# Front of a retention and mixture-of-experts kernel reordered, W1's first half moved between values and state product, scores in four 32 by 128 tiles

### What does this kernel compute?

```python
def _retention(x, Wq, Wk, Wv, Wg, Wo, gn_s, gn_b, Dm, cos, sin):
    Q = _rotate((x @ Wq).reshape(B, S, H, DH), cos, sin)
    K = _rotate((x @ Wk).reshape(B, S, H, DH), cos, -sin)
    V = (x @ Wv).reshape(B, S, H, DH)
    att = jnp.einsum('bnhd,bmhd->bhnm', Q, K) * Dm
    Y = jnp.einsum('bhnm,bmhd->bnhd', att, V)
    mu = Y.mean(-1, keepdims=True)
    var = Y.var(-1, keepdims=True)
    Y = (Y - mu) * jax.lax.rsqrt(var + EPS)
    Y = Y.reshape(B, S, D) * gn_s + gn_b
    G = jax.nn.swish(x @ Wg)
    return G * Y @ Wo
...
for i in range(L):
    Yr = _retention(_layer_norm(X, ln_scale, ln_bias), Wq[i], Wk[i], Wv[i], Wg[i], Wo[i],
                    gn_scale[i], gn_bias[i], Dm, cos, sin) + X
    X = jax.nn.gelu(_layer_norm(Yr, ln_scale, ln_bias) @ W1[i]) @ W2[i] + Yr
...
# the experts, on the normalised input xf of N = 4096 rows
scores = jax.nn.softmax(xf @ wg, axis=-1)
top1 = jnp.argmax(scores, axis=-1)
slot = jnp.where(valid, top1 * capacity + rank, trash)
h = jax.nn.gelu(jnp.einsum('ecd,edf->ecf', eb, W1) + b1[:, None, :], approximate=False)
y = jnp.einsum('ecf,efd->ecd', h, W2) + b2[:, None, :]
out_flat = jnp.where(valid[:, None], gathered, 0.0) * combine_w[:, None]
...
x = x + retention_layers(xn) + experts(xn)
```

### What does the change do?

- `scores`: the two key halves `m` of a block, two matmuls of 32 by 64 weights at column positions 0 and 64, become one matmul of 32 by 128 weights; 32 matmuls in a step instead of 64, with the same data.
- W1's first half moves from behind `earlier` to between `values` and `earlier`. The output bank of `values` and `earlier` (bank 3) now stands in the table of bank uses.
- Front: in steps -1 and 2, and in step -1 on ScalarE, the gate's rows, logits and copies and `ranks` come behind the projections or the transposes of q and k; one sum takes bank 3 instead of 1 in steps 0 to 2; ScalarE runs one Identity activation of a single column ahead of its first step.

```diff
--- before.py
+++ after.py
@@ -249,16 +249,17 @@
             sems(n, GC) for n in ("scores_psum", "probs_ready", "qkv_psum", "qkv_read", "qk_ready"))
         merged, summed, slot_ready = (sem(n) for n in ("merged", "summed", "slot_ready"))
 
-        ALWAYS, EARLY, LATE = range(-1, STEPS + 3), range(-1, RANKS_AT + 1), range(RANKS_AT + 1, STEPS + 3)
+        ALWAYS, EARLY, MID, LATE = (range(-1, STEPS + 3), range(-1, 0), range(0, RANKS_AT + 1),
+                                    range(RANKS_AT + 1, STEPS + 3))
         BANK_USES = [
             ("var", 1, -1, vare_ready, ALWAYS), ("wo", 7, -2, attn_added, ALWAYS), ("w2", 4, -3, ffn_added, ALWAYS),
             ("t1", 0, 1, xT_ready, ALWAYS), ("s0", 2, 0, probs_ready[0], ALWAYS), ("s1", 5, 0, probs_ready[1], ALWAYS),
             ("s2", 6, 0, probs_ready[2], ALWAYS), ("s3", 7, 0, probs_ready[3], ALWAYS), ("v", 0, 1, v_ready, ALWAYS),
             ("p0", 1, 1, qkv_read[0], ALWAYS), ("p1", 2, 1, qkv_read[1], ALWAYS), ("g", 5, 1, gate_ready, ALWAYS),
             ("p2", 6, 1, qkv_read[2], ALWAYS), ("p3", 7, 1, qkv_read[3], ALWAYS), ("t2", 0, -2, x2T_ready, ALWAYS),
-            ("w1a", 1, -2, ha_ready, ALWAYS), ("w1b", 5, -2, hb_ready, ALWAYS), ("rt", 7, -1, z1_ready, ALWAYS),
+            ("y", 3, 0, y_ready, ALWAYS), ("w1a", 1, -2, ha_ready, ALWAYS), ("w1b", 5, -2, hb_ready, ALWAYS), ("rt", 7, -1, z1_ready, ALWAYS),
             ("tq", 2, 1, q_ready, ALWAYS), ("tk", 0, 1, kT_ready, ALWAYS), ("kv0", 6, 1, kv_read, ALWAYS),
-            ("kv1 early", 1, 1, kv_read, EARLY), ("kv1", 4, 1, kv_read, LATE),
+            ("kv1 early", 1, 1, kv_read, EARLY), ("kv1 mid", 3, 1, kv_read, MID), ("kv1", 4, 1, kv_read, LATE),
         ]
         PLACE = {use[0]: i for i, use in enumerate(BANK_USES)}
 
@@ -297,7 +298,7 @@
             return (2 * k, 2 * k + 1) if k < DOUBLE else (k + DOUBLE,)
 
         def odd_sums(t):
-            return "kv1 early" if t in EARLY else "kv1"
+            return "kv1 early" if t in EARLY else "kv1 mid" if t in MID else "kv1"
 
         def run_steps(step, experts):
             for t in range(-1, STEPS + 3):
@@ -423,8 +424,8 @@
             def gate_rows(t, g):
 
                 pe.wait_ge(xn_ready, g + 1)
-                if g in (2, 5):
-                    need(pe, y_ready, t)
+                if g == 5:
+                    pe.wait_ge(kv_read, t + 1)
                 elif g in (4, 7):
                     pe.wait_ge(v_ready, t + 2)
                 for j in range(GC):
@@ -487,9 +488,8 @@
 
             def experts():
 
-                for b in (0, 1, 2, 4, 5, 6, 7):
+                for b in range(8):
                     pe.wait_ge(*last_use(b, 0, EXPERTS_AT))
-                pe.wait_ge(y_ready, EXPERTS_AT)
                 run_experts(expert)
                 for s in (e_y_ready[1], e_ha_ready[FB - 1], e_hb_ready[FB - 1]):
                     pe.wait_ge(s, E)
@@ -512,13 +512,12 @@
             def scores():
 
                 for i in range(SUBS):
-                    for m in range(2):
-                        for r in range(4):
-                            rows = cols(r, 32)
-                            last = pe.matmul(place(f"s{r}")[cols(m, HP), cols(i, HP)], kT[rows, i, m], qT[rows, cols(i, HP)],
-                                             start=True, stop=True, tile_position=(32 * r, HP * m))
-                            if i == SUBS - 1 and m == 1:
-                                last.then_inc(scores_psum[r], 1)
+                    for r in range(4):
+                        rows = cols(r, 32)
+                        last = pe.matmul(place(f"s{r}")[:, cols(i, HP)], kT[rows, i].rearrange("p m n -> p (m n)"),
+                                         qT[rows, cols(i, HP)], start=True, stop=True, tile_position=(32 * r, 0))
+                        if i == SUBS - 1:
+                            last.then_inc(scores_psum[r], 1)
 
             def values(par):
 
@@ -603,15 +602,13 @@
                     else:
                         pe.wait_ge(xhat_ready, n(0))
                     transposes("t1", lambda j: xhat[:, j, :], t1_psum)
-                if t == RANKS_AT:
-                    ranks()
                 if sa:
                     pe.wait_ge(kT_ready, n(0))
                     pe.wait_ge(q_ready, n(0))
                     for r in range(4):
                         free(f"s{r}", t)
                     scores()
-                if gated:
+                if len(gated) == 3:
                     gate_rows(t, gated[0])
                 if sp_:
                     if t in (-1, NG - 1):
@@ -635,9 +632,10 @@
                 if sp_:
                     project(t, 2)
                     project(t, 3)
+                if t == RANKS_AT:
+                    ranks()
                 if len(gated) == 2:
-                    gate_logits(gated[0])
-                    gate_rows(t, gated[1])
+                    gate_rows(t, gated[0])
                 if len(gated) == 3:
                     gate_logits(gated[1])
                     gate_rows(t, gated[2])
@@ -648,18 +646,20 @@
                     pe.wait_ge(x2hat_ready, n(-2))
                     transposes("t2", lambda j: xhat2[:, j, :], t2_psum)
                 if sa:
-                    need(pe, y_ready, n(-1))
+                    free("y", t)
                     pe.wait_ge(vpair_ready, n(0))
                     pe.wait_ge(probs_ready[3], n(0))
                     values(par).then_inc(av_done, 1)
+                if sf:
+                    free("w1a", t)
+                    pe.wait_ge(x2T_ready, n(-2))
+                    mm(place("w1a")[:, :], w1_all[:, layer_of(t - 2), 0:P], x2T[:, :]).then_inc(w1a_psum, 1)
+                if sa:
                     pe.wait_ge(scanned, n(0))
                     earlier().then_inc(inter_done, 1)
                 if len(gated) == 3:
                     gate_logits(gated[2])
                 if sf:
-                    free("w1a", t)
-                    pe.wait_ge(x2T_ready, n(-2))
-                    mm(place("w1a")[:, :], w1_all[:, layer_of(t - 2), 0:P], x2T[:, :]).then_inc(w1a_psum, 1)
                     free("w1b", t)
                     mm(place("w1b")[:, :], w1_all[:, layer_of(t - 2), P:2 * P], x2T[:, :]).then_inc(w1b_psum, 1)
                 if sg and t < STEPS:
@@ -672,12 +672,15 @@
                     free("tk", t)
                     transposes("tk", lambda j: qk[:, j, P:2 * P], tk_psum)
                     if len(gated) == 2:
-                        gate_logits(gated[1])
+                        gate_logits(gated[0])
+                        gate_rows(t, gated[1])
                     free("kv0", t)
                     pe.wait_ge(v_ready, n(1))
                     sums(t, 0)
                     free(odd_sums(t), t)
                     sums(t, 1).then_inc(kv_psum, 1)
+                    if len(gated) == 2:
+                        gate_logits(gated[1])
 
             run_steps(step, experts)
 
@@ -744,6 +747,9 @@
                 act.copy(rstdx[:, :].rearrange("p (h d) -> p h d", d=DH),
                          rstd[:, :].unsqueeze(2).to_broadcast([P, GC * H, DH])).then_inc(rstdx_ready, 1)
 
+            act.wait_ge(cleared, 1)
+            act.activation(tanhT[:, 0:1], power[:, 0:1], ACT.Identity)
+
             def step(t, par, n):
                 sp_, sa, sg, sf, sh = stages(t)
                 gated = GATED.get(t, ())
@@ -771,8 +777,8 @@
                     act.wait_ge(g_psum, n(1))
                     need(act, gate_ready, n(0))
                     act.activation(tanhT[:, :], place("g")[:, :], ACT.Tanh, scale=0.5).then_inc(tanh_ready, 1)
-                if gated:
-                    gate_copy(gated[-1])
+                if len(gated) == 3:
+                    gate_copy(gated[2])
                 if sf:
                     act.wait_ge(t2_psum, n(-2))
                     need(act, w1b_psum, n(-3))
@@ -786,6 +792,9 @@
                     act.wait_ge(v_ready, n(1))
                     need(act, av_done, n(-1))
                     pair_heads(1 - par)
+                    if t == -1:
+                        apply1(t, n)
+                        gate_copy(gated[0])
                 if sa:
                     act.wait_ge(inter_done, n(0))
                     need(act, zT_ready, n(-2))
@@ -810,7 +819,9 @@
                         last = act.activation(kT[:, :, m, :], place("tk")[:, :].rearrange("p (i n) -> p i n", n=HP),
                                               ACT.Copy, scale=cst[:, HEADMASK + m:HEADMASK + m + 1])
                     last.then_inc(kT_ready, 1)
-                if t + 2 < STEPS:
+                if t == -1:
+                    gate_copy(gated[1])
+                elif t + 2 < STEPS:
                     apply1(t, n)
                 if t == RANKS_AT - 1:
                     act.wait_ge(g_shifted, 1)
```

### What did one profiled run look like?

The page is one execution under the profiler, slowest core; times in us unless marked ns, Lnnn a source line. Parts: engine busy times, 40 slices in busy tenths (PEclk is TensorE's granted clock), DMA queues, the critical chain, the costliest instruction groups (busy, mean ns, idle before and its releaser), DMA issues.

```text
span 680.7 us, 32960 instructions
## 1 busy us (share of the span) xinstructions
PE 613.3 (90%) x14236; PEld 499.0 (73%) x14236; DVE 476.4 (70%) x1522; ACT 414.3 (61%) x841; POOL 431.4 (63%) x420
## 2 busy tenths in 40 slices
PE   3678889997999998998998998999999999999755
PEld 3556678885777777886886887887887887878633
DVE  5879868897111116887887887887887888887641
ACT  2455757777424233876776776777677777777322
POOL 4662487876001116888788888887887887786530
PEclk9699999999999999999999999999999999999966
DMA  9930011002225220000000000000000000000001
GB/s 274 372 117 4 11 34 31 26 24 61 94 77 147 77 72 21 13 12 11 11 12 12 12 11 15 12 8 8 8 7 8 8 8 24 24 23 23 18 17 31
DMA packets 27200, 30.21 MB, mean 44 GB/s; under 512 B 3112, under 2 KB 21808, under 8 KB 26800
## 3 DMA queue, kind: packets, MB, share of 16 engines
q1 hardware_dynamic: 23696, 21.28, 10.0%
q0 software_dynamic: 3072, 6.82, 3.3%
q10 hardware_dynamic: 288, 0.01, 0.0%
HBM read 18.65 MB, written 9.45 MB: 41 GB/s over the span
## 4 chain that ended last, share of the span: by engine, by line
PE 40%; POOL 9%; issue 7%; DVE 4%; ACT 1%; POOLq 0%; DMA 0%; DVEq 0%; ACTq 0%
PE bank L417 21%; PE bank L412 6%; POOL rstd L1105 5%; PE bank L518 4%; PE bank L537 3%; PE bank L527 3%; POOL rs L1105 2%; PE bank L545 2%; POOL rows_now L1146 1%; ACT xhat L713 1%; PE bank L577 1%; DVE rc L833 1%; DVE probs L833 1%; DVE stats L871 1%; DVE rs_ L833 1%
## 5 line engine op out<-in xcount | busy, mean ns | idle before, releaser
L1105 POOL TENSOR_TENSOR rstd<-vare,power 128x16 f32<-128x16 f32 x64 | 186.6, 2917 | 46.4 <-DVE vare L1023 44.2
L417 PE MATMUL bank<-wqkv_all,xT 128*128 128x256 f32 (+1 forms) x512 | 99.2, 337 | 3.3 <-issue 3.3
L713 ACT ACTIVATE xhat<-res,nmr,rs 128x128 f32<-128x128 f32 x224 | 92.0, 485 | 12.9 <-POOL nmr L1123 12.9
L1105 POOL TENSOR_TENSOR rs<-ve,power 128x4 f32<-128x4 f32 x72 | 74.0, 1029 | 39.0 <-DVE ve L880 32.2
L833 DVE TENSOR_TENSOR probs<-bank,cst 128x512 f32<-128x512 f32 x128 | 79.4, 682 | 24.0 <-PE bank L518 23.9
L417 PEld LDWEIGHTS bank<-wqkv_all,xT 128*128 128x128 f32 x512 | 76.3, 195 | 24.3 <-issue 18.8
L1172 POOL TENSOR_TENSOR qk<-rc,rs_ 128x256 f32<-128x256 f32 x100 | 71.1, 731 | 19.3 <-DVE rs_ L833 19.3
L417 PE MATMUL bank<-x2T,w_all 128*128 128x512 f32 x128 | 67.2, 648 | 2.3 <-ACT x2T L779 1.9
L417 PE MATMUL bank<-w_all,hT 128*128 128x128 f32 x512 | 65.6, 284 | 0.8 <-ACT hT L800 0.8
L417 PEld LDWEIGHTS bank<-w_all,hT 128*128 128x128 f32 x512 | 62.9, 200 | 2.3 <-issue 2.3
L412 PE MATMUL bank<-cst,xhat 128*128 128x128 f32 x256 | 40.5, 283 | 21.7 <-ACT xhat L713 9.8
(11 more groups left out here) (108 smaller groups left out, 1276.3 us busy)
## 6 DMA issues: line engine op xcount, KB each, us to landing
e_room<-in_ew SPq DMA_DIRECT2D x16, 256.0 KB, 3.3
slot_x<-e_hT SPq DMA_DIRECT2D x8, 320.5 KB
e_room<-slot_x SPq DMA_DIRECT2D x8, 320.0 KB
slot_y<-e_room POOLq DMA_DIRECT2D x8, 320.0 KB, 4.4
xin<-in_x SPq DMA_DIRECT2D x8, 256.0 KB, 7.3
out<-xin SPq DMA_DIRECT2D x8, 256.0 KB, 2.5
ropec<-in_rope_c SPq DMA_DIRECT2D x2, 512.0 KB, 6.8
ropes<-in_rope_s SPq DMA_DIRECT2D x2, 512.0 KB, 7.9
```

The source lines that it names most:

```text
L417: return pe.matmul(dst, lhsT, rhs, start=start, stop=stop)
L713: last = act.activation(row(dst, j), row(x, j), ACT.Identity, bias=nmr[:, j:j + 1], scale=rs[:, j:j + 1])
L1105: return nc.gpsimd.tensor_tensor(out, v, power[:, 0:v.shape[1]], ALU.pow)
```

### How fast was the old version?

| | before |
|---|---|
| time, median of 3 runs | 687.08 us (687.03 to 687.52) |
| profiled execution | 682.58 us, span 680.7 us |
| PE busy | 613.3 us (90%), 14236 matmul records |
| PEld (weight loads) busy | 499.0 us (73%) |
| DVE busy | 476.4 us (70%) |
| ACT busy | 414.3 us (61%) |
| POOL busy | 431.4 us (63%) |
| PE busy, 0 to 80 us of the span | 53 of 80 us |
| PE busy, 250 to 640 us | 373.7 of 390 us |
| instruction queue of the DMA (q8) | 113 packets, 1.85 MB |

### What was expected?

The prediction took TensorE to bound the kernel where the change acts, busy 373.7 of 390 us. It summed 687 + 8 (scores) - 9 (gaps) - 3 (front) = 683 us and predicted 682.5 us, range 665 to 692.

### Faster or slower?

Change in run time: +0.73%.

| | before | after |
|---|---|---|
| time, median of 9 runs each, same chip | 687.03 us (684.61 to 688.86) | 691.01 us (689.19 to 695.40) |
| ratio of the means to before | | 1.0073, 95% interval 1.0049 to 1.0098 |
| span of the profiled execution | 680.7 us | 687.4 us |
| PE busy | 613.3 us | 637.0 us |
| PE waiting for nothing that the profile shows (sum of the "issue" waits) | 19.9 us, 21 times | 0.6 us, once |

The loss is small, but the whole interval lies above 1. The profiled execution of the kernel before is 4.5 us faster than its median, that of the changed kernel 1.8 us, so the two spans differ by 6.7 us where the medians differ by 4.0. Terms read from the traces are set against the first number.

A forecast was written before the change was run, and what follows sets the result against it.

The forecast's parts named there:

- The mechanism of the scores: Scores in four tiles: 128-column weight loads keep a tile some 109 ns, 0.25 us more a step, +8 us.
- Its other outcome: Scores: if loads of the four row tiles cost less than read, they save 13 us and it ends near 665.
- the one on the moved half of W1: Behind values: W1's first half spreads the dense small matmuls at no new wait, sharing the -9 us with fewer score records.
- a gain of 9 us: Before the state product: 11 us of unexplained TensorE gaps, guessed to be late instructions, shrink by 9 us.
- the way to a slower kernel: Gaps only move to other lines, front gives 1 us, scores cost 8 to 11 us: 696 us; chance of slower 0.28.
- The front's 3 us: Front: projections and q and k transposes lose 5.9 us of waits for VectorE's rows, counted as -3 us.

### Why the kernel became slower, and where the prediction went wrong

**Main cause.** Two parts of the change make TensorE's steps longer, on an engine that was busy 96% of the steady part, and together they cost more than the pauses that vanish. The scores in four tiles of 32 by 128 take 0.42 us more in each step, 1.94 instead of 1.52 us, 13 us over 31 steps. W1's first half between values and state product takes 0.20 us more in each step, 6 us, and stalls within the sums (the products of k and values behind the transposes) come with it, 2.5 us between 120 and 650 us. That is over 21 us, against 19.3 us of pauses saved (19.9 us before, 0.6 us after). The changed kernel's trace also has 41.2 us at the lower granted clock against 34.3; if half of the 6.9 us more is lost, an estimate, that is up to 3.4 us. Each part alone made the kernel slower: the scores 688.4 against 684.1 us, ratio 1.0068 (1.0043 to 1.0094), W1's half 692.7 against 684.1 us, ratio 1.0109 (1.0043 to 1.0175). Their losses do not add up to the measured 1.0073, since pauses stay with either alone (4.4 and 13.7 us) and hardly any with both. So neither can be named the whole cause: with the scores put back to eight tiles the changed kernel stood at 1.0122 (1.0073 to 1.0171), with W1's half put back at 1.0053 (1.0024 to 1.0083). The new front alone changed nothing, 1.0001 (0.9978 to 1.0025).

**The mechanism of the scores was foreseen, its size was not.** The prediction read from the lengths of weight loads (110 ns at 32 columns, 130 at 64, 192 at 128) that a load of 128 columns keeps a tile about 109 ns, so that half as many records would not be quicker. The trace shows just that: four records start within 20 ns, and such a round of four takes 112 ns. Doubling the loads while halving the columns moved took a step's scores from 1.94 to 3.70 us, so the columns moved do not set the pace; and values, in four tiles with the same 64 columns moved but 32 loaded, have rounds of 56 ns, so the load does. On this the Trainium skill, "TensorE: Matmul & The Clock Gate", section "LDWEIGHTS (loading the stationary operand)", has a load of P columns at P / 1.2 ns, by the columns and not the rows; the estimate from it, 107 ns for 128 columns, is close to the 112 ns measured. The term was put at 0.25 us a step, 8 us in all, and is 0.42 us and 13 us: sixteen rounds are 1.74 us from the first start to the last, and another 0.2 us pass until the next group starts. The prediction added 0.11 for that, and set a time between starts (1.85) against a busy time (1.59) where 1.52 was the like number. Its other outcome, 665 us if a load costs less, was added up loosely: 687 less 13, 9 and 3 is 662.

**The step that failed is the one on the moved half of W1.** It was given no cost, and a share in a gain of 9 us for scattering the pauses behind values. Moved alone it made the kernel slower, 692.7 against 684.1 us, ratio 1.0109 (1.0043 to 1.0175). Put at nothing, the move measured 6 us of passages and 2.5 us of stalls, more than the gain of 4.5 us that was forecast for the whole change. Two things were missed.

- The order of tiled and full matmuls has a price. The first full matmul behind a tiled group starts its successor after 533 ns instead of 429, the last in front of a tiled group after 522. A half of W1 set between values and state product adds one passage of each kind, 0.20 us a step, 6 us in all. The Trainium skill, "TensorEngine Tiling (Array Packing)", section "Key Properties", says that changing the tiling mode drains TensorE; the trace agrees that such a passage costs time, about 0.1 us each.
- A long matmul set between two dense groups mostly moved the pauses, it didn't end them. In front of and within the state product they fell from 11.0 to 2.5 us, but those within the scores and the projections rose from 5.8 us (2.1 and 3.7) to 9.6 us, and in all 13.7 of 19.9 us stayed. Beside them come stalls of 0.16 to 0.21 us within the sums, too short for the list of waits: between 120 and 650 us, 13 of 26 groups of sums are over 0.1 us longer than the usual 0.565 us from first to last start in the changed kernel, 10 with W1's half alone moved, and one in the kernel before, one in each of the two kernels with four-tile scores and W1 unmoved, three with the new front alone. They do not follow the instruction packets as the long pauses do (they end 0.5 to 3.8 us behind one in the changed kernel), and their cause stays open.

**The pauses go with the supply of instructions, and the number of records counts most.** The prediction guessed that the pauses behind values are instructions that come late, and put 9 us on their end. The guess fits the traces; the gain was twice as large, 19.3 us, and by luck it covers most of the costs that were missed. So the loss came out as small as 4 us, and also not by the way to a slower kernel that the prediction gave 0.28, in which the pauses only move to other lines. In four traces (the kernel before, and with the scores, W1's half or the front changed alone) every issue pause over 0.2 us that PE has between 120 and 650 us, 45 of them, ends 1.2 to 1.6 us after a packet of the instruction queue has landed:

```
kernel before      packet starts, takes     pause of PE
                   311.42, 1.00             312.38 to 313.79
                   318.30, 1.29             319.82 to 321.00
                   417.39, 1.08             418.61 to 419.75
                   465.00, 0.94             466.52 to 467.31
                   512.29, 1.26             513.90 to 514.95
```

Packets of 256 records start 4.9 us apart in the median before and 5.4 us with the four-tile scores alone. The scores' 128 fewer records a step, matmuls and loads, took the pauses from 19.9 to 4.4 us without W1's move; with both it is 0.6. The Trainium skill, "Runtime: NRT & Kernel Launch", section "Instruction fetch mechanics", has TensorE's instructions fetched in blocks of 256, at a cost that is mostly hidden. The blocks agree with 16 packets less for 4096 records less; if the pauses are that cost, it is not hidden here, with 19.9 us in the kernel before. That a packet's landing and the pause's end belong together is shown by their nearly constant distance in four kernels, and that fewer records mean fewer pauses by the scores' change alone; that the late delivery is what makes TensorE stop is the likely reading and wasn't tested by itself.

**The front's 3 us were not there.** The waits for the rows of xn that the prediction wanted back (5.9 us) fell to 0.8 us with the new front alone, but TensorE only reached the next wait sooner: the transposes of q and k stood 2.5 us for GpSimd, and the first scores 4.1 us for VectorE, which has to read the sums (`halfsums`) before a bank is free. VectorE comes to them behind the rows of later groups and worked without a pause from 16.25 to 27.8 us, so it read them 0.9 us earlier than before and no more, and the first scores started 0.9 us earlier, at 27.41 instead of 28.30 us. With the new front alone:

```profile
...
26.47 0.19 DVE L1014 COPY halfsums<-nothing 128x32 f32<-128x32 f32 x1
26.56 0.61 DVE L843 TENSOR_TENSOR halfsums<-bank,cst 128x128 f32<-128x128 f32 x2
...
```

```profile
...
27.41 2.25 PE L518 MATMUL bank<-qT,kT 32*64 32x64 f32 x128 [4.08 <-DVE halfsums L843]
...
```

and before:

```profile
...
27.35 0.19 DVE L1004 COPY halfsums<-nothing 128x32 f32<-128x32 f32 x1
...
```

```profile
...
28.30 2.36 PE L518 MATMUL bank<-qT,kT 32*64 32x64 f32 x128 [0.18 <-DVE halfsums L833]
...
```

Measured alone the front is worth 0.0% (0.9978 to 1.0025).

**The sum over the traces.** The spans differ by 6.7 us. The 23 steps from the ninth start of values to the last take 370.1 us before and 372.9 after, 2.8 us more: 9.2 for the scores, 4.5 for W1 and 2.4 in the sums, less 11.8 of issue pauses, make 4.3; a pause makes its step longer than is listed (one of 1.14 us by 1.36), which takes off some more. The stretch ahead of them, from the first start of values over the experts to the ninth, takes 229.0 and 233.3 us, 4.3 us more: its pauses go from 6.1 to 0.6 us, but its other listed waits rise from 10.6 to 12.9 us and its time at the lower granted clock from 3.4 to 13.7 us, beside the longer scores and W1; these were not taken apart. Before and behind the two stretches the changed kernel is 0.3 us shorter. What the clock costs can be read in one place. In the changed kernel, behind waits of 0.98 and 1.79 us, the third group of scores and the projections behind it run at the lower level (1.2 GHz, granted 0.53 in the mean of 66.4 to 73.2 us), and take 3.69 and 3.34 us instead of the 2.02 and 2.02 us of a steady step:

```profile
...
63.94 0.63 PE L413 MATMUL bank<-cst,xhat 128*128 128x128 f32 x4 [0.98 <-ACT xhat L727]
66.36 3.69 PE L517 MATMUL bank<-qT,kT 32*128 32x64 f32 x64 [1.79 <-DVE res L844]
69.98 3.34 PE L418 MATMUL bank<-wqkv_all,xT 128*128 128x128 f32 x12
...
```

```profile
...
66.40:73.20 6.80, 6.80 (x77) 6.45 (x78) 4.10 (x15) 1.10 (x3) 6.23 (x4) 0.53 0.01 2
...
```

The kernel before does the same stretch at 1.00:

```profile
...
66.40:73.20 6.80, 6.80 (x197) 5.49 (x199) 6.14 (x22) 3.12 (x7) 6.45 (x4) 1.00 0.01 2
...
```

**What stays open.** By the profiled execution, the scores changed alone cost 0.6 us, by the medians of 10 and 13 runs 4.3 us: how the pauses fall in the timed executions isn't known. The moved half costs 1.1% alone, and 0.2% on top of the four-tile scores (1.0073 against 1.0053, with intervals that overlap). The traces give a part of that difference: alone it comes with 48.1 us at the lower clock against 34.3 before, on top of the scores both kernels have 41.2 us. The mean granted clock of the timed runs says that the clock is a part of the losses: it is 0.970 in the kernel before, 0.969 with the scores alone, 0.966 with W1's half alone and 0.962 with the scores put back, and in the runs on the second chip 0.967 in the kernel before and with the new front alone, 0.962 with W1's half put back. An estimate from these, where each lost share counts in full, is 1.2 of the 4.0 us by which the mean of the scores alone lies above that of the kernel before, 2.9 of 8.0 for W1's half alone, and all of the 3.4 for W1's half put back. Why the lower clock falls more often in the changed kernels wasn't settled.

### What carries over to other kernels?

For small tiled matmuls count what one tile does between two starts, its weight load above all: four tiles took 56 ns a round with 32 columns loaded and 112 ns with 128. Merging two 64-column weights into one of 128 halves the records but doubles the columns of a load, and pays only where the number of records or the supply of instructions sets the pace; here, alone, it saved 15.5 us of pauses for 13 us of loads in one trace, and was 4.3 us slower by the medians. Keep tiled groups side by side, since a passage between tiled and full matmuls cost 0.1 us here; and before a front is reordered, look for the next wait behind the one that is taken away.

### What did the runs show of the hardware that was not expected?

- A passage from tiled to full matmuls costs 104 ns, the passage back 93 ns.
- The issue pauses over 0.2 us between 120 and 650 us end 1.2 to 1.6 us behind the landing of an instruction packet, in 45 of 45 cases in four kernels, though each packet fills its queue for only about 1 us in 5.
- Within a group of small sums one record starts 0.16 to 0.21 us late in half of the steps once W1's half is moved, at no constant distance from a packet.
- With the scores' loads doubled the granted clock fell to half again and again in the steady part, 47.8 us between 120 and 600 us, though PE was busy 476.5 of these 480 us; the changed kernel, with half as many of these loads, has none there.
